# A selective-scan kernel with an expert stage: the scan input is formed from two time halves on two row halves of TensorE, the step projection in 32-row parts, the first expert's rows by pairs

### What does this kernel compute?

```python
xb = silu(conv4(x_norm @ in_w_x) + cb)              # 512 channels
dt, B, C = split(xb @ xp_w)                         # 16 + 16 + 16
delta = softplus(dt @ dtw + dtb)                    # step size
dA = exp(delta[..., None] * -exp(a_log))            # 512 channels x 16 states
mi = delta[..., None] * B[:, :, None, :] * xb[..., None]
v = 0.6 * v + mi_t                                  # over time: the scan input
h = dA_t * h + v                                    # over time: the scan
y = (einsum(h, C) + Dp * xb) * silu(z)
x = x + y @ out_w
# experts: 8, each takes its 1024 best tokens, gate * (silu(x @ w1) @ w2), added back at its tokens
```

### What was edited?

A block of 64 steps is cut into two halves of 32. `ut` and `mv` are laid out on 128 rows: rows 0-15 the state at the start of the block, rows 32-63 the first half's steps, rows 64-95 the second half's, rows 96-111 the state at the middle of the block. A unit is four products of 64 rows and 256 columns in place of two of up to 128 rows and 512 columns; each half of the rows writes the steps of its own half, and the second pair waits for the first (both halves write both banks of `pv`, in turns). The state at the middle comes from a further product for each block and a copy by ScalarE; the last column of `mv` serves the state at the block's end. A unit waits for both halves of the scan two units before.

```diff
 def v_unit(g, c, u):
...
-                for h in range(N // HN):
-                    if c or u >= 2:
-                        pe.wait_ge(s["scan_done"], 2 * NU * g + 2 * u - 3 + h)
-                    mm = pe.matmul(pv[u % 2][:, h * HN:(h + 1) * HN, :], ut[q][b][:, et * P:(et + 1) * P],
-                                   mv[q][b][:, h * HN:(h + 1) * HN, :], start=True, stop=True)
-                mm.then_inc(s["v_done"], 1)
+                if c or u >= 2:
+                    pe.wait_ge(s["scan_done"], 2 * NU * g + 2 * u - 2)
+                def part(k, h):
+                    rows, to = slice(k * SPAN, (k + 1) * SPAN), slice(h * HN, (h + 1) * HN)
+                    return pe.matmul(pv[u % 2][:, to, k * HT:(k + 1) * HT], ut[q][b][rows, et * P:(et + 1) * P],
+                                     mv[q][b][rows, to, 0:HT], start=True, stop=True)
+                part(0, 0)
+                part(1, 1).then_inc(s["v_half_done"], 1)
+                pe.wait_ge(s["v_half_done"], NU * g + u + 1)
+                part(0, 1)
+                part(1, 0).then_inc(s["v_done"], 1)
 def u_block(b):
...
-                        mm = pe.matmul(flat[slot][BT:BT + N, :], mv[from_q][from_b][:, :, BT - 1],
+                        mm = pe.matmul(flat[slot][0:N, :], mv[from_q][from_b][:, :, HT],
                                        ut[from_q][from_b][:], start=True, stop=True)
+                        if b:
+                            mm = pe.matmul(flat[slot][MID_ROW:MID_ROW + N, :], mv[q][b - 1][0:SPAN, :, HT - 1],
+                                           ut[q][b - 1][0:SPAN, :], start=True, stop=True)
+            def mid_state(g, c):
+                q, slot = c % 2, job_u(0, c, NB - 1) % 2
+                pe.wait_ge(s["moving_done"], NB * (g + 1))
+                pe.wait_ge(s["proj_read"], job_u(g, c, NB - 1) + 1)
+                take_waits(pe, s["waited_pe"])
+                pe.matmul(flat[slot][MID_ROW:MID_ROW + N, :], mv[q][NB - 1][0:SPAN, :, HT - 1],
+                          ut[q][NB - 1][0:SPAN, :], start=True, stop=True).then_inc(s["mid_done"], 1)
 def moving(b):
...
-                    dve.tensor_tensor(mv[q][b][0:BT, :, :],
-                                      tri[:].rearrange("p (o t) -> p o t", o=1).broadcast_to([BT, N, BT]),
+                    dve.tensor_tensor(mv[q][b][:],
+                                      tri[:].rearrange("p (o t) -> p o t", o=1).broadcast_to([P, N, EDGE]),
...
 def ut_copy(b):
...
+                    if b:
+                        i = act.activation(ut[q][b - 1][MID_ROW:MID_ROW + N, :], flat[j % 2][MID_ROW:MID_ROW + N, :],
+                                           ACT.Copy)
 def dt_proj(g, c):
...
+                for e in range(2):
+                    for i in range(2):
+                        m, r = (2 * i + e) * P, i * DT_ROW
+                        mm = pe.matmul(pp[slots_[i]][:, e, :].rearrange("p (b t) -> p b t", b=NB), w_dt[r:r + ROWS, m:m + P], dbc[r:r + ROWS, :, TIME_ROW:KU],
                                        start=True, stop=True)
 def hidden(e):
...
+                    if e == 0:
+                        pe.wait_ge(pair_in[j], 32)
...
             make_list(0)
-            make_list(1)
             for e in range(NX):
                 hidden(e)
-                if e == 0:
-                    make_list(2)
-                    make_list(3)
-                elif e + 3 < NX:
-                    make_list(e + 3)
+                if e + 1 < NX:
+                    make_list(e + 1)
                 result(e)
```

More of the change, by code:

```diff
@@ L45 @@
 TJ = TC // P
-KV = BT + 64
+HT = BT // 2
+SPAN = P // 2
+TIME_ROW, MID_ROW = 32, 96
+KU = TIME_ROW + BT
+EDGE = HT + 1
 HN = 8
@@ L49 @@
 DBC = 96
-B_ROW, C_ROW = 32, 64
+B_ROW, DT_ROW, C_ROW = 32, 64, 80
+PAD = 32
+ROWS = 32
 U_FLOOR = 2.0 ** -80
@@ L152, in build_mamba @@
         ident = sb("ident", [P, P])
-        tri = sb("tri", [BT, BT])
+        tri = sb("tri", [P, EDGE])
         zcol = sb("zcol", [P, 1])
@@ L161, in build_mamba @@
         xnT = [sb(f"xnT{q}", [P, DK, TC]) for q in range(2)]
-        tmp1 = sb("tmp1", [P, ET * TC])
-        t1 = tmp1[:, :].rearrange("p (e t) -> p e t", e=ET)
+        tmp1 = sb("tmp1", [P, PAD + ET * TC])
+        t1 = tmp1[:, PAD:PAD + ET * TC].rearrange("p (e t) -> p e t", e=ET)
         tmp3 = sb("tmp3", [P, ET * (TC + TAPS - 1)])
@@ L172, in build_mamba @@
         dl = [sb(f"dl{q}", [P, ET, TC]) for q in range(2)]
-        dbc = sb("dbc", [DBC, TC])
-        mv = [[sb(f"mv{q}{b}", [KV, N, BT]) for b in range(NB)] for q in range(2)]
-        ut = [[sb(f"ut{q}{b}", [KV, E]) for b in range(NB)] for q in range(2)]
+        dbc = sb("dbc", [DBC, NB, P])
+        mv = [[sb(f"mv{q}{b}", [P, N, EDGE]) for b in range(NB)] for q in range(2)]
+        ut = [[sb(f"ut{q}{b}", [P, E]) for b in range(NB)] for q in range(2)]
         da = [sb(f"da{e}", [P, NB, N, BT]) for e in range(ET)]
@@ L193, in build_mamba @@
         s = {n: sem("s_" + n) for n in (
-            "x_copied", "const_loaded", "ident_loaded", "carry_loaded", "w_x_loaded", "w_z_loaded", "w_xp_loaded",
+            "x_copied", "const_loaded", "ident_loaded", "w_x_loaded", "w_z_loaded", "w_xp_loaded",
             "w_out_loaded", "rate_loaded", "ln_ssq_done", "rstd_done", "rate", "zeroed", "x_loaded",
@@ L200, in build_mamba @@
             "nsum_done", "gate_done", "out_done", "xo_loaded", "xo_done", "xo_stored", "sq_done",
-            "halo_set", "padded", "sum_open", "diag_set", "waited_sp", "waited_pe",
+            "halo_set", "padded", "one_set", "v_half_done", "mid_done", "mid_read", "sum_open", "diag_set", "waited_sp", "waited_pe",
             "waited_pool", "quarters_added", "halves_added", "eighths_added", "xk_done", "seeded")}
@@ L287, in store_c @@
                 sp.dma_start(c_dram[q].rearrange("b n t -> n b t"),
-                             dbc[C_ROW:C_ROW + N, :].rearrange("n (b t) -> n b t", b=NB)
+                             dbc[C_ROW:C_ROW + N, :, TIME_ROW:KU]
                              ).then_inc(s["c_stored"], 16)
@@ L380, in prologue @@
                 act.wait_ge(s["zeroed"], 1)
+                act.wait_ge(s["ident_loaded"], 16 * (1 + NL))
+                act.wait_ge(s["padded"], 2 * NB + 2)
+                for to in (0, MID_ROW):
+                    act.activation(dbc[B_ROW:B_ROW + N, :, to:to + N],
+                                   ident[B_ROW:B_ROW + N, B_ROW:B_ROW + N].rearrange("p (o n) -> p o n", o=1
+                                                                               ).broadcast_to([N, NB, N]),
+                                   ACT.Copy).then_inc(s["one_set"], 1)
             def set_diag(l):
@@ L505, in dbc_copy @@
                     act.wait_ge(s["c_stored"], 16 * g)
-                act.activation(dbc[:], flat[job_xp(0) % 2][0:DBC, 0:TC], ACT.Copy).then_inc(s["proj_read"], 1)
+                act.activation(dbc[:, :, TIME_ROW:KU], flat[job_xp(0) % 2][0:DBC, 0:TC].rearrange(
+                    "p (b t) -> p b t", b=NB), ACT.Copy).then_inc(s["proj_read"], 1)
             def softplus_in(g, c):
@@ L538, in f, with mid_copy @@
                     act.wait_ge(s["proj_done"], job_u(g, c, b) + 1)
-                    rows = BT if b == 0 and starts_layer(c) else BT + N
-                    act.activation(ut[q][b][0:rows, :], flat[j % 2][0:rows, :], ACT.Copy
-                                   ).then_inc(s["proj_read"], 1)
-                return f
+                    if b == 0 and starts_layer(c):
+                        act.activation(ut[q][b][TIME_ROW:SPAN, :], flat[j % 2][TIME_ROW:SPAN, :], ACT.Copy)
+                        i = act.activation(ut[q][b][SPAN:KU, :], flat[j % 2][SPAN:KU, :], ACT.Copy)
+                    else:
+                        i = act.activation(ut[q][b][0:KU, :], flat[j % 2][0:KU, :], ACT.Copy)
+                    if b:
+                        i = act.activation(ut[q][b - 1][MID_ROW:MID_ROW + N, :], flat[j % 2][MID_ROW:MID_ROW + N, :],
+                                           ACT.Copy)
+                    i.then_inc(s["proj_read"], 1)
+                return f
+            def mid_copy(g, c):
+                q, j = c % 2, job_u(0, c, NB - 1)
+                act.wait_ge(s["mid_done"], g + 1)
+                act.activation(ut[q][NB - 1][MID_ROW:MID_ROW + N, :], flat[j % 2][MID_ROW:MID_ROW + N, :], ACT.Copy
+                               ).then_inc(s["mid_read"], 1)
             def exps(et, n0, n1):
@@ L582, in front @@
                     ut_copy(b)(0, 0)
+                mid_copy(0, 0)
                 for f in (xnT_scale, halo_front, xb_copy(0), xb_copy(1), halo_keep, conv_out(0)):
@@ L618, in _ @@
                      ("own", seed(1)),
-                     ("front", exps(0, 10, N)),
+                     ("front", exps(0, 10, 13)),
+                     ("front", mid_copy),
+                     ("front", exps(0, 13, N)),
                      ("pre", conv_out(0))]
@@ L670, in f @@
                     if i == 0:
+                        if c == 1:
```

(116 more changed lines are left out.)

### What did one profiled run look like?

The page is one execution under the profiler, slowest core; times in us unless marked ns, Lnnn a source line. Parts: engine busy times, 40 slices in busy tenths (PEclk is TensorE's granted clock), DMA queues, the critical chain, the costliest instruction groups (busy, mean ns, idle before and its releaser), DMA issues. The chain is left out here.

```text
span 2654.8 us, 30769 instructions
## 1 busy us (share of the span) xinstructions
PE 2302.3 (87%) x8040; PEld 1378.0 (52%) x8040; DVE 1989.9 (75%) x3026; ACT 1710.9 (64%) x3950; POOL 1921.3 (72%) x1045
## 2 busy tenths in 40 slices
PE   6999999999999998999999999999999856239994
PEld 4455555555555555555555555555555436126662
DVE  1888888888888887888888888888888863762212
ACT  5777777777777777777777777777777624012223
POOL 1788888888888887888888888888888870036772
PEclk8999999999999999999999999999999875569997
DMA  5688888888888888889888888888888886214555
GB/s 171 113 158 157 154 157 156 156 155 156 157 154 157 154 159 153 159 157 165 156 157 157 155 157 155 156 156 155 156 155 155 151 135 210 90 32 95 98 103 149
DMA packets 294721, 390.23 MB, mean 147 GB/s; under 512 B 16864, under 2 KB 206560, under 8 KB 294560
## 3 DMA queue, kind: packets, MB, share of 16 engines
q0 software_dynamic: 215760, 257.98, 63.1%
q1 hardware_dynamic: 77280, 130.65, 15.2%
q10 hardware_dynamic: 1584, 0.54, 0.1%
HBM read 124.36 MB, written 34.08 MB: 60 GB/s over the span
## 5 line engine op out<-in xcount | busy, mean ns | idle before, releaser
L1039 POOL TENSOR_TENSOR da<-da,cb 128x1024 f32<-128x1024 f32 x512 | 1385.9, 2707 | 310.5 <-DVE first L942 183.1
L937 DVE TENSOR_TENSOR_SCAN da<-da,pv 128x512 f32<-128x512 f32 x1024 | 1193.9, 1207 | 17.7
L767 PE MATMUL pv<-mv,ut 128*128 128x512 f32 x2048 | 1020.1, 621 | 115.9 <-DVE da L937 115.9
L555 ACT ACTIVATE da<-dl,rate 128x256 f32<-128x256 f32 x2048 | 845.8, 495 | 34.9 <-PE pY L778 30.4
L767 PEld LDWEIGHTS pv<-mv,ut 128*128 128x128 f32 x2048 | 377.0, 194 | 510.2 <-DVE da L937 264.8
L931 DVE TENSOR_TENSOR pv<-pv,first 128x16 f32<-128x16 f32 x512 | 90.2, 176 | 246.0 <-PE pv L767 238.0
L662 PE MATMUL pp<-xnT,w_in 128*128 128x256 f32 x1024 | 253.5, 393 | 2.8 <-ACT xnT L448 2.8
L662 PEld LDWEIGHTS pp<-xnT,w_in 128*128 128x128 f32 x1024 | 205.9, 201 | 94.4 <-issue 68.0
L688 PE MATMUL pp<-tmp,wdiag 128*128 128x256 f32 x1024 | 239.6, 382 | 0.0
L1070 POOL DMA_DIRECT2D da<-da x128 | 214.6, 1677 | 30.3 <-DMA da<-da 29.3
L688 PEld LDWEIGHTS pp<-tmp,wdiag 128*128 128x128 f32 x1024 | 191.7, 190 | 76.9 <-issue 54.7
(11 more groups left out here) (153 smaller groups left out, 2625.6 us busy)
## 6 DMA issues: line engine op xcount, KB each, us to landing
da<-da POOLq DMA_DIRECT2D x128, 1024.0 KB, 8.5
cb<-c_rows SPq DMA_DIRECT2D x128, 512.0 KB, 5.9
da<-da POOLq DMA_DIRECT2D x128, 512.0 KB, 6.0
da<-da POOLq DMA_DIRECT2D x128, 256.0 KB, 6.9
xo<-seq SPq DMA_DIRECT2D x32, 256.0 KB, 4.4
seq<-xo SPq DMA_DIRECT2D x32, 256.0 KB, 2.2
w<-in_w SPq DMA_DIRECT2D x16, 512.0 KB, 5.5
x_in<-seq SPq DMA_DIRECT2D x31, 256.0 KB, 2.8
```

The lines of the kernel that those rows point to most:

```text
L555: ins_ = act.activation(da[et][:, :, n, :], dl[q][:, et, :].rearrange("p (b t) -> p b t", b=NB), ACT.Exp, scale=rate[c // NC][:, et, n:n + 1])
L767: mm = pe.matmul(pv[u % 2][:, h * HN:(h + 1) * HN, :], ut[q][b][:, et * P:(et + 1) * P], mv[q][b][:, h * HN:(h + 1) * HN, :], start=True, ...
L937: dve.tensor_tensor_scan(a[:, to], a[:, to], v[:, to], 0.0, ALU.mult, ALU.add).then_inc(s["scan_done"], 1)
L1039: pool.tensor_tensor(h, h, cb[:, b, :], ALU.mult).then_inc(s["p_done"], 1)
```

### What were the times without the change?

| | |
|---|---|
| Median of 3 runs | 2654.08 us (2652.47 to 2656.54) |
| The profiled execution | 2656.64 us, span 2654.8 us, mean granted TensorE clock 0.934 |
| TensorE busy | 2302.3 us (87%) |
| VectorE busy | 1989.9 us (75%) |
| ScalarE busy | 1710.9 us (64%) |
| GpSimd busy | 1921.3 us (72%) |

### Did it help?

The kernel now needs 2.5% more time.

The changed kernel takes 2723.53 us (2716.84 to 2729.83, 4 runs) against 2655.31 us: a ratio of 1.0254, 95% interval 1.0219 to 1.0289. It is slower by 68 us.

The account below looks back on a forecast made before the run. TensorE, the fuller engine, was taken to bound each chunk; 2.8 us less there and 2.3 us less for VectorE, partly hidden, gave 2 us a chunk, 65 us over 32 chunks, plus about 10 us: 2580 us, range 2500 to 2715.

Parts of the forecast that it names:

- The scan-input unit goes from 1.88 to 1.5 us: TensorE's scan-input units in the layer stage: overlapping row halves save 0.38 us each, 6.1 us a chunk.
- The middle states cost 4 x 1.04 us: TensorE in each chunk: four added products of 1.04 us for the mid states, 4.2 us more.
- TensorE's sum over a chunk falls by 2.8 us: Layer stage: TensorE's work falls 2.8 us a chunk; with VectorE's saving, partly hidden, 2 us a chunk reaches the time.
- the step projection: TensorE in each chunk: the step projection saves about 0.9 us.
- VectorE's `moving` gets 2.3 us a chunk shorter: VectorE in the layer stage: `moving` shrinks from 1.20 to 0.62 us, 2.3 us a chunk less.
- The expert stage gives back about 10 us: Expert stage, where TensorE waits 16.2 us for the first gather: pairs and a later second list return about 10 us.
- It ends slower if the halves hardly overlap: Units near 2.0 us plus mid states lengthen TensorE some 5 us a chunk, partly hidden: about 2720 us; slower 0.33.
- The clock was the strongest rival: Follow-up rival: TensorE's clock halves in every chunk, 6.8 us long; with narrow middle states, time stays above 2680 us.
- The wait between two pairs: TensorE, between the two pairs of products in a scan-input unit: a new wait of about 0.3 us.

### Why was the prediction wrong?

The prediction was 2580 us, 75 us faster; it came out at 2723.5 us, 68 us slower. **The main cause of the loss is the four products a chunk that form the state at the middle of each block.** Cut from 512 to 16 columns with all else kept (so that most of that state is missing), the kernel took 2617.0 us instead of 2723.5 us: 107 us, more than the whole loss, and a kernel 1.5% faster than before. Their cost had been foreseen; what failed is the sum that set larger savings against it.

Point by point:

- *The scan-input unit goes from 1.88 to 1.5 us because its two row halves overlap.* Right in kind: with the same eight passes ordered so that the halves can't overlap, a unit holds TensorE 2.24 us instead of 1.40 us, and the kernel takes 3035.7 us. "TensorE: Matmul & The Clock Gate" of the Trainium skill says in "Part 3: Packing small matmuls" that products at different tile positions of the array run concurrently; this pair of orders, 1.40 against 2.24 us, agrees. The saving was set too large: 1.88 us is the busy time of a row, and the next work began 1.72 us after the unit's start. It is 0.32 us a unit, 5.1 us a chunk, not 6.1.
- *The middle states cost 4 x 1.04 us.* Right within 7%: 0.97 us each from start to next start, 3.9 us a chunk. A product of 64 rows takes 601 ns a pass and one of 128 rows 604 ns, so the fewer rows save nothing by themselves.
- *TensorE's sum over a chunk falls by 2.8 us, VectorE's by 2.3 us, and 2 us of it reach the time, since TensorE's work is what a chunk waits for.* **This is the step that failed**, in its sum and in how it was used. The sum left out that products of 128 rows get longer beside the new ones of 64 rows: a projection between two units holds TensorE 1.92 us instead of 1.73 us, and by the same distances all such groups that run at full clock take about 1.7 us a chunk longer. With 5.1 us off for the units, 0.7 us off for the step projection (1.73 to 1.07 us, where 0.9 us had been counted) and 3.9 us added for the middle states, TensorE's work fell by some 0.2 us a chunk, not by 2.8 us (an estimate from these distances).
- The use of it: a saving spread over 16 units was set against an addition that stands in one place, and both were given the same worth. Nor does a whole chunk wait for TensorE: in the kernel before, VectorE makes the additions of units 7 to 14 (683.6 to 712.1 us in the chunk read) without waiting for it once. A chunk grew by 2.4 us, from 65.9 us (65.6 in the prediction) to 68.3 us. By VectorE's additions it grew by 3.3 us between units 7 and 0, where the middle states stand and TensorE works without a pause at the end (25.7 us from unit 11, about 23.1 us before). It shrank by only 0.1 us between units 0 and 5, and by 0.8 us between units 5 and 7, where the step projection stands. Between units 0 and 5 the shorter unit runs into the next wait: TensorE now stands there before the products that take in the sums over the states, mostly for ScalarE (24.7 us from 100 to 2100 us). In the kernel before, with units as short as the paired ones and nothing else changed, the time was 2654.0 us against 2655.5 us, no gain; there TensorE stood at that place 84.6 us instead of 12.1 us for the DMA sums.
- *What was left out besides:* a unit now waits for both halves of an earlier scan. That line alone in the old kernel cost 0.58% (0.41 to 0.74%), 11 to 20 us.
- *VectorE's `moving` gets 2.3 us a chunk shorter.* Measured 1.20 to 0.66 us, 2.2 us a chunk. VectorE then waits longer before units 14 and 15. Putting those operations back into their old places changed nothing (2727.2 us), since TensorE sets the time there.
- *The expert stage gives back about 10 us, by pairs of gathers and a later second list.* It gave 16.7 us. By TensorE's waits most of it is the later list: 9.4 and 5.3 us before the second list's products are gone, while the waits for gathered rows fell only from 16.2 to 14.3 us.
- *It ends slower if the halves hardly overlap, about 2720 us.* That the time came so close is luck: the halves overlap, and the time is lost all the same.

The clock was the strongest rival. After the change TensorE's granted clock falls to 1.2 GHz once in every chunk, behind some 5 us in which it mostly waits for VectorE. The kernel with the narrow middle states has the same fall (mean granted clock 0.901) and is faster than the kernel before (0.934). The changed kernel's trace also bounds what the fall costs: TensorE works at the lower clock in unit 10 and the projection behind it, but unit 12 has to wait for VectorE's scan of unit 10 in any case, and VectorE comes to that scan from unit 7 on without a wait for TensorE.

```profile
730.03 2.33 DVE L998 TENSOR_TENSOR_SCAN da<-da,pv 128x512 f32<-128x512 f32 x2
...
732.61 1.47 PE L823 MATMUL pv<-mv,ut 64*128 64x256 f32 x8
```

The scan ends at 732.36 us and unit 12 starts 0.25 us later. At full clock it could have started at most that much earlier, some 8 us over 32 chunks (an estimate): the clock does not explain a loss of 68 us. No run with the clock held up measured it.

What stays open: how the other 38 us of gain (2655.1 to 2617.0 us with narrow middle states) divide. 17 us lie in the expert stage; the remaining 21 us are the sum of `moving`, the step projection, the units, the longer products beside them and the coarser wait. Why products of 128 rows get longer beside those of 64 was not isolated.

### What carries over to other kernels?

Do not net a saving against an addition over a whole period: cut the period at the waits, and count in each stretch only what is done there, because the engine that is full in one stretch waits in the next. In a kernel where four engines and the DMA are close to each other a shorter operation may be worth nothing while a longer one counts for most of its length (here 0.32 us less for each unit of the old kernel brought 0 us, and 0.84 us more for each unit of the changed one cost 312 us, of the 430 us that 512 units give). Look at the neighbours of a changed operation as well: what was not edited can get longer. Measure a gain alone, by a kernel that simply leaves out that share of the work, before building the rearrangement that is to bring it.

### What did the runs show of the hardware?

Two products on rows 0-63 and 64-127 overlap although each float32 product is two passes: a scan-input unit of eight passes of 256 columns holds TensorE 1.40 us with a wait in its middle, against 2.24 us in an order without overlap. The step projection on 32-row parts, pairs on rows 0-31 and 64-95, went from 1.73 to 1.07 us from start to next start with the same eight passes (739.53 to 741.26 us before, 708.18 to 709.25 us after), with no wait between them.

Products of 128 rows take longer beside products of 64 rows. Eight passes of 256 columns between two units held TensorE 1.73 us before and hold it 1.93 us after, sixteen 3.46 and 3.65 us, four passes of 128 columns 0.44 and 0.59 us (medians, from start to next start). In the old kernel with units of 416 columns on all rows they stay at 1.73, 3.46 and 0.44 us, so it is not the unit's length. In most of these groups it is some 0.1 us for each side on which 64-row products stand; the reason was not isolated.

The wait between two pairs is cheap but not free. The weight loads of the unit at 707.65 us, in the kernel with narrow middle states (start, us, idle before):

```profile
707.65 0.30 PEld L823 LDWEIGHTS pv<-mv,ut 64*128 64x128 f32 x4
708.42 0.30 PEld L823 LDWEIGHTS pv<-mv,ut 64*128 64x128 f32 x4 [0.47 <-PE pv L823]
709.05 0.39 PEld L785 LDWEIGHTS pp<-ident,tmp 128*96 128x96 f32 x4 [0.33 <-issue]
```

From load to next load the first pair with its wait takes 0.77 us, the second without one 0.63 us: by that difference the wait costs 0.14 us, where 0.3 us had been estimated.
